# Softmax sums spread over the partitions as sums, and a reciprocal of the whole bank

**Profile.** One profiled execution on the slowest core, in us unless ns is written; L12 is line 12 of the kernel. 1 busy time (PEld: TensorE's weight loads), 2 busy tenths in 40 slices (PEclk: granted clock), 3 DMA queues, 4 the chain that ended last, 5 costly groups with the idle time before them and its releaser, 6 DMA issues.

```text
span 1081.4 us, 16669 instructions; the slowest of 8 cores (1070.9 to 1081.4 us)
## 1 busy us (share of the span) xinstructions
PE 965.9 (89%) x5177; PEld 467.3 (43%) x5248; DVE 690.5 (64%) x992; ACT 472.1 (44%) x539; POOL 287.0 (27%) x173
## 2 busy tenths in 40 slices
PE   1688768898999999999999969999999999999996
PEld 1566643333433333334444434444444444444442
DVE  0389867687767666635887765555557998442444
ACT  1056656788998999993323211111111552000000
POOL 2677543122222222200011032222224213422200
PEclk9899979999999999999999989999999999999999
DMA  9999901889799989749579743444446815844033
GB/s 279 338 337 329 338 35 53 257 262 317 257 308 300 302 274 323 270 156 291 177 214 308 251 161 117 156 151 145 148 147 222 270 58 167 262 154 152 34 156 156
DMA packets 33201, 233.34 MB, mean 216 GB/s; under 512 B 3680, under 2 KB 4832, under 8 KB 5088
## 3 DMA queue, kind: packets, MB, share of 16 engines
q1 hardware_dynamic: 30384, 220.22, 61.7%
q10 hardware_dynamic: 2448, 9.96, 2.7%
q0 software_dynamic: 288, 2.10, 0.6%
HBM read 219.69 MB, written 12.58 MB: 215 GB/s over the span
## 4 chain that ended last, share of the span: by engine, by line
PE 70%; DMA 11%; DVE 8%; issue 5%; ACT 3%; POOL 2%; SPq 0%; DVEq 0%; ACTq 0%; POOLq 0%
PE ps L789 19%; PE ps L876 15%; PE ps L619 11%; PE ps L643 9%; DMA ring<-x_pc 7%; PE ps L742 5%; PE ps L846 4%; PE ps L659 3%; ACT e L1411 2%; DMA yt<-x_own 1%; DVE ring L1141 1%; DMA x_dram<-yt 1%; POOL xT L409 1%; DMA ring<-w_pc 1%; PE ps L499 1%
## 5 line engine op out<-in xcount | busy, mean ns | idle before, releaser
L1411 ACT ACTIVATE e<-ps,negB 128x1024 bf16<-128x1024 f32 (+2 forms) x288 | 289.0, 1040 | 39.5 <-PE ps L619 27.8
L463 POOL TENSOR_SCALAR wq<-ring 128x2048 bf16<-128x2048 int32 x64 | 129.0, 2025 | 431.4 <-DVE ring L1141 243.3
L789 PE MATMUL ps<-xqA,wq 128*128 128x512 bf16 x1024 | 223.2, 380 | 1.7 <-POOL wq L463 1.7
L619 PE MATMUL ps<-q,kf 128*128 128x512 bf16 (+3 forms) x561 | 163.1, 364 | 17.7 <-ACT e L1411 11.9
L876 PE MATMUL ps<-wq,hT 128*128 128x512 bf16 x753 | 165.1, 379 | 0.8
L643 PE MATMUL ps<-e,zt 128*128 128x512 bf16 (+3 forms) x564 | 160.8, 365 | 4.1 <-ACT e L1411 3.1
L789 PEld LDWEIGHTS ps<-xqA,wq 128*128 128x128 bf16 x1024 | 100.3, 98 | 122.5 <-issue 3.5
L452 POOL CAST wob<-ring 128x2048 bf16<-128x2048 f32 x32 | 61.0, 1908 | 226.3 <-DMA ring<-wo_pc 112.5
L1472 ACT ACTIVATE rl<-ps 128x512 f32<-128x512 f32 x64 | 38.2, 597 | 183.1 <-PE ps L789 164.2
L876 PEld LDWEIGHTS ps<-wq,hT 128*128 128x128 bf16 x768 | 75.1, 98 | 90.6
L742 PE MATMUL ps<-wp,q 128*128 128x512 bf16 x501 | 112.6, 383 | 1.1 <-DVE yt L1169 0.6
(11 more groups left out here) (158 smaller groups left out, 1034.0 us busy)
## 6 DMA issues: line engine op xcount, KB each, us to landing
ring<-w_pc SPq DMA_DIRECT2D x128, 1024.0 KB, 7.2
ring<-x_pc SPq DMA_DIRECT2D x32, 1024.0 KB, 13.8
ring<-wo_pc SPq DMA_DIRECT2D x32, 1024.0 KB, 9.8
out_own<-y SPq DMA_DIRECT2D x8, 1024.0 KB, 3.9
y<-x_own SPq DMA_DIRECT2D x4, 1024.0 KB, 8.3
x_dram<-yt ACTq DMA_DIRECT2D x4, 1024.0 KB, 10.9
y<-x_dram ACTq DMA_DIRECT2D x4, 1024.0 KB, 10.1
yt<-x_own SPq DMA_DIRECT2D x2, 1024.0 KB, 24.3
```

Of the source, the lines that this page charges most:

```text
L463: p.tensor_scalar(wq[n % 8][:], ringi[SLOT[("wf", n)]][:], 1.0, -1.0, op0=ALU.min, op1=ALU.max).then_inc(pool4_, 1)
L619: i = e.matmul(ps[:, at0 + o_:at0 + o_ + w], Kf[:, ko:ko + P], rhs, start=True, stop=not p_.diag)
L789: i = e.matmul(bank(bnk), wq[n % 8][:, k % 4 * 512 + b * P:k % 4 * 512 + (b + 1) * P], ap3(xqA, half * 4 * D + k * P, [[OWN * D, P], [D, 4 ...
L1411: a.activation(E[k % 3][:, 0:p_.width], ps[:, at0:at0 + p_.width], AF.Exp, scale=CSC, bias=negB[:, p_.n:p_.n + 1]).then_inc(act2, 1)
```

**Starting point.**

- time, median of 3 runs: 1085.01 us (1084.0 to 1085.35)
- the profiled execution's own time, its span: 1083.23 us, 1081.4 us
- TensorE, VectorE, ScalarE, GpSimd busy: 965.9, 690.5, 472.1, 287.0 us
- chain that ended last: TensorE 70%, DMA 11%, VectorE 8%, ScalarE 3% of the span
- exponential of a pair (L1411): 1.11 us for 128x1024
- multiplication by the bank (L1078), 128x512: 0.68 us
- tiny products (L674), first and last start: 165.5 and 487.5 us
- wide product (L681), first and last start: 168.4 and 489.0 us

**Task.**

```python
scores = jnp.einsum('bgrqd,bgkd->bgrqk', qg, k_states) / jnp.sqrt(jnp.asarray(dqk, dtype=x.dtype))
scores = jnp.where(causal, -jnp.inf, scores)
attn = jax.nn.softmax(scores, axis=-1)
out = jnp.einsum('bgrqk,bgkv->bgrqv', attn, v_states)
...
return out @ w_o
```

**Patch.** The wide product now takes row 0 itself, with one row of ones, so that each partition holds the 512 sums. VectorE then takes the reciprocal of the whole bank (128x512, in place) and multiplies. The four tiny products, the reciprocal of four columns, the diagonals and their buffers are gone. The wide product stands where the tiny ones stood, and VectorE's two operations one step of the loop later.

```diff
-        dg = [at(f"dg{i}", 512, BF16, R_S + 2048 + 1024 * i) for i in range(2)]
-        dgE = at("dge", 512, BF16, R_W + 55296)
-        rec = small("rec", 12)
...
-        SUMS_AT, SPREAD_AT = {}, {}
+        SPREAD_AT = {}
         for n_ in range(32):
-            k_ = LAST_OF[n_] + 2 if n_ >= 4 else EARLY + 3 * n_
-            SUMS_AT.setdefault(k_, []).append(n_)
-            SPREAD_AT.setdefault(k_ + 2, []).append(n_)
+            SPREAD_AT.setdefault(LAST_OF[n_] + 2 if n_ >= 4 else EARLY + 3 * n_, []).append(n_)
...
-                def sums(n):
+                def spread(n):
                     e.wait_ge(dve2, c("dve2", "o", n))
...
-                    for b in range(4):
-                        i = e.matmul(bank(norm_bank(n))[:, b:b + 1], ob_of(n)[0:1, b * P:(b + 1) * P], onesb[0:1, 0:1],
-                                     start=True, stop=True)
-                    i.then_inc(pe2, 1)
-                    c.up("pe2", "l", n)
-
-                def spread(n):
-                    e.wait_ge(dve2, c("dve2", "dg", n))
-                    e.matmul(bank(norm_bank(n)), onesb[:], dg_of(n)[:], start=True, stop=True).then_inc(pe2, 1)
+                    e.matmul(bank(norm_bank(n)), onesb[0:1, :], ob_of(n)[0:1, :], start=True, stop=True).then_inc(pe2, 1)
                     c.up("pe2", "bc", n)
...
                 def unnormed(n):
...
-                        v.wait_ge(pe2, c("pe2", "l", n - 2))
+                        v.wait_ge(pe2, c("pe2", "bc", n - 2))
...
-                def weigh(n):
-                    r0 = n % 2 * 4 if n >= 4 else 8
-                    last = n - 2 if n >= 6 else n - 1
-                    v.wait_ge(pe2, c("pe2", "l", n))
...
-                    done2(v.reciprocal(rec[:, r0:r0 + 4], bank(norm_bank(n))[:, 0:4]))
...
-                    done2(v.tensor_tensor(ap3(dg_of(n), 0, [[512, P], [P, 4], [1, P]]),
-                                          ap3(constb, 0, [[NCB, P], [0, 4], [1, P]]),
-                                          ap3(rec, r0, [[12, P], [1, 4], [0, P]]), op=ALU.mult), "dg", n)
-
                 def normed(n):
                     v.wait_ge(pe2, c("pe2", "bc", n))
-                    v.wait_ge(dve2, c("dve2", "o", n))
+                    done2(v.reciprocal(bank(norm_bank(n)), bank(norm_bank(n))))
+                    v.wait_ge(dve2, c.now("dve2"))
                     done2(v.tensor_tensor(Q4[n // 4][:, n % 4 * 512:(n % 4 + 1) * 512], ob_of(n)[:], bank(norm_bank(n)),
                                           op=ALU.mult), "ot", n)
...
-                    for n in SPREAD_AT.get(k, ()):
+                    for n in SPREAD_AT.get(k - 1, ()):
                         normed(n)
-                    for n in SUMS_AT.get(k, ()):
-                        weigh(n)
```

**After the run.** Slower: a run takes 3.0% more time than it did.

The changed kernel took 1116.74 us (median of 4 runs, 1114.51 to 1118.81) against 1084.51 us for the kernel before; the ratio is 1.0302, 95% interval 1.0286 to 1.0318. The forecast was 1080 us, between 1076 and 1100.

What follows compares the result with a forecast made beforehand. TensorE and ScalarE together were taken to bound attention, with VectorE having room to spare; 1085 - 3 (tiny products) - 1.5 (end of attention) - 0.5 (waits) = 1080 us, between 1076 and 1100.

Steps and rivals of the forecast that it cites:

- a fixed 8 to 10 ns more and no more per column: VectorE's whole-bank reciprocal in attention: over a TENSOR_SCALAR only a fixed extra, so a bank takes some 0.7 us.
- the rival: Attention's short turns ahead of 300 us: unpipelined divider, bank 2.5 to 5 us, TensorE waits, about 1097 us; slower 0.40.
- Nothing waits for it: VectorE in attention: it gains 0.38 us per turn with a 0.7 us bank reciprocal, and no engine waits for that.
- 3 us for the tiny products: TensorE in attention: four products hold it 0.18 us per turn, 5.8 us over 32 turns, about half counted.
- 1.5 for the end of attention: End of attention: the last wide product comes at 487.5 instead of 489.0 us, 1.5 us gained.
- 0.5 for waits: Mid-stage in attention: TensorE's waits for the diagonal go, perhaps 0.5 us gained.
- the mid-stage part: Attention before its end: the tiny products' 3 us and the diagonal waits' 0.5 us together.

**Why the prediction was wrong.**

The main cause: the reciprocal of a 128x512 bank takes 3.37 us on VectorE, not 0.7. With that one operation replaced by a copy of the same shape (0.70 us, sums multiplied in and not divided by) and all else as in the change, the kernel took 1073.37 us, 0.9931 of the time before; with the reciprocal it takes 1.0302. The difference, 0.0371 or 40 us, is the reciprocal's length and what follows from it. It falls into attention: with the copies, attention's first and last exponential start 334.6 us apart, with the reciprocals 378.3, and what comes behind takes the same time.

**The step that failed: "a fixed 8 to 10 ns more and no more per column."** I compared 164 and 178 ns for a reciprocal of 1 and 4 columns with 154 and 170 ns for another operation, saw the same rise, and concluded that 512 columns cost the same as well. A half bank took 1765 ns and a whole one 3365: 1600 / 256 = 6.25 ns per column; a copy of the same banks took 369 and 698 ns, 1.29 per column. Over three columns the difference of these rates is 3 x 5 = 15 ns, no more than the 16 ns by which the comparison operation rose on its own. The rows that I read could not tell the two cases apart, and I read them as if they could. The 14 ns of the reciprocal alone, 4.7 ns per column, gave 2.5 us for a bank; I had that number and put it in the rival.

The Trainium skill bears on it: "VectorE: DVE Perf Modes", section "First, the fixed hardware budget", says that a reciprocal is done by an iterated divide with a repeat count of 8. If each of eight passes took the 1.0417 ns per column that the Trainium skill's "Vector Engine (DVE) Microarchitecture Reference", section 5.2 "Measured stream behaviour on trn2", gives for built-in one- and two-source operations, that would be an estimated 8.3 ns per column and 4.3 us per bank; the runs measured 6.25 ns and 3.37 us, and 1.29 ns per column for a copy. The direction agrees, the size doesn't.

**The rival had the mechanism and was too small.** It gave 1097 us for a bank of 2.5 to 5 us, with 1.4 to 4 us more VectorE time per turn. Measured, VectorE has 3.37 - 0.18 - 0.90 = 2.3 us more per turn, inside that range, and the kernel took 1117 us. What I had left out is how the loss grows in the shortest turns. With the reciprocal in turns 0 to 11 alone (copies elsewhere) the kernel lost 29 us against copies everywhere, 2.4 us per reciprocal, nearly the whole 2.67 us by which it is longer than a copy; in turns 12 to 31 alone it lost 12 us, 0.6 us each. In the short turns the engines wait for one another: TensorE, in program order, stood 5.28 us before one wide product until VectorE had finished the turn before, and ScalarE 6.64 us behind it.

The granted clock fell in the same stretch, from 0.91 over 180 to 220 us before to 0.70 after on the slowest core, with TensorE partly at 1.2 GHz (0.85 us for two products of 512 columns instead of 0.43) after these idle times. With copies it was 1.00. How much of the 29 us the lower clock makes, and how much the waiting itself, was not separated by a run. The cores of the changed kernel's trace speak for the waiting: over 165 to 250 us cores 0 and 5 had a clock of 0.86 and cores 1, 3, 4 and 7 one of 0.78, and the first two did 48 pairs each, the other four 47 to 49. But no core ran the reciprocals in that stretch at 1.00, so this stays open.

**"Nothing waits for it" was wrong in the long turns as well.** There VectorE had room on average, but its queue is in order: the copy of a folded weight stands behind the reciprocal, a multiplication and a weight sum, and TensorE waits for that copy. With the reciprocal in turns 16 to 31 alone (ratio 1.0001, 7.6 us above copies everywhere) TensorE idled 4.2 us for it between 290 and 480 us, in three waits; with copies everywhere it has no such wait. That it is VectorE's queue and not the place of the one wait was seen by moving the wide product two pairs later: its wait for the turn's copy fell from 11.9 to 1.0 us, the weight folding's rose from 6.4 to 13.5, and the time stayed (ratio 1.0317 against 1.0302).

**The gain that was forecast is there, and was larger.** I counted 3 us for the tiny products, 1.5 for the end of attention and 0.5 for waits, 5 in all; with a copy in place of the reciprocal the arrangement gained 7.5 us. The end came as forecast: before, 1.83 us lie between the first tiny product of the last turn (487.41 us) and the output projection (489.24); with copies, where the wide product stands alone, 0.30 us (478.29 to 478.59). These are the lines, before and then with copies:

```profile
487.41 0.23 PE L674 MATMUL ps<-onesb,ob 1*128 1x1 bf16 x4 [1.19 <-DVE ob L1059]
...
489.01 0.38 PE L681 MATMUL ps<-dg,onesb 128*128 128x512 bf16 x1 [1.37 <-DVE dg L1071]
...
489.24 2.98 PE L742 MATMUL ps<-wp,q 128*128 128x512 bf16 x7
```

```profile
478.29 0.37 PE L666 MATMUL ps<-ob,onesb 1*128 1x512 bf16 x1 [1.19 <-DVE ob L1042]
...
478.59 5.31 PE L725 MATMUL ps<-wp,q 128*128 128x512 bf16 x16
```

So the mid-stage part is 6 us instead of 3.5. Some of it lies early: before 250 us every core did 75 pairs with copies and 68 to 72 before, where the clock over 180 to 220 us was 0.91 to 1.00 instead of 1.00 throughout. No run split it into products, waits and clock.

**What to carry to other kernels.**

The cost per element of an operation can't be read from its times at 1 and 4 columns, where nearly all is fixed cost (164 of 178 ns here); two widths that differ by hundreds are needed, or a bound from the worst slope that the rows allow. And where an engine with room to spare is given a longer operation, ask what stands behind it in its queue and how long the shortest turn is: the average load of a stage hides both. A change that saves a round trip by making every partition repeat the same arithmetic pays only if that operation is cheap per column: with 1.29 ns per column this one gained 7.5 us, with 6.25 it lost 32.

**What was not expected of the hardware.**

A VectorE reciprocal on a PSUM bank, float32 and in place, costs 6.25 ns per column (1765 ns for 256, 3365 for 512), a copy there 1.29 (369 and 698 ns), nearly five times less. The product of one row with ones has about the same time as one with 128 rows: 371 to 384 ns (shortest and median) in the changed kernel, against 376 to 378 before.
